# Two scans of a graph network that read their values from PSUM banks

### Which function is being tuned?

```python
h = relu(layernorm(x))
msg = concat([h[dst], h[src] - h[dst]]) @ W0 + b0
x = x + relu(segment_max(msg, dst))          # no edge: 0
h = relu(layernorm(x))
alpha = softmax(concat([proj(h)[src], proj(h)[dst], edge_proj]) @ W_att + b_att, axis=0)
g = gelu(gelu(concat([h[src], h[dst], edge_attr]) @ W1 + b1) @ W2 + b2)
out = x + scatter_add(alpha * (g @ W3 + b3), dst)
```

### What was edited?

In the first stage ScalarE writes the messages with their bias back into bank 4, where the matmuls left them, and the scan reads bank 4; the buffer `m_a` is no longer used there. The next group's message matmuls wait for the scan (`a_max`) instead of the bias (`a_biased`). In the third stage VectorE writes the weighted messages to banks 6 and 7 instead of the SBUF buffer `hd`, and the scan reads them there. Bank 6 held the softmax's sum, so its reciprocal is taken before the first group instead of at the first group's output.

```diff
 def max_a(n):
-    dve.tensor_tensor_scan(run[:, d, :], flags[:, n * GE:(n + 1) * GE], m_a[:, d, :],
+    dve.tensor_tensor_scan(run[:, d, :], flags[:, n * GE:(n + 1) * GE], bank[4][:, :],
                            run[:, 1 - d, GE - 1:GE], ALU.mult, ALU.max).then_inc(a_max, 1)
...
 def weigh(n):
-    dve.tensor_tensor(hd[:, d, :], m_a[:, d, :], bank[d][:, :], ALU.mult).then_inc(c_wm, 1)
+    dve.tensor_tensor(bank[6 + d][:, :], m_a[:, d, :], bank[d][:, :], ALU.mult).then_inc(c_wm, 1)
...
 def sum_c(n):
-    dve.tensor_tensor_scan(run[:, d, :], flags[:, n * GE:(n + 1) * GE], hd[:, d, :],
+    dve.tensor_tensor_scan(run[:, d, :], flags[:, n * GE:(n + 1) * GE], bank[6 + d][:, :],
                            run[:, 1 - d, GE - 1:GE], ALU.mult, ALU.add).then_inc(c_sum, 1)
...
 def add_out(n):
-    if n == 0:
-        dve.wait_ge(s_sum, 1)
-        dve.reciprocal(sm[:, 3:4], bank[6][:, 0:1]).then_inc(s_inv, 1)
-        dve.wait_ge(s_inv, 1)
...
+dve.wait_ge(s_sum, 1)
+dve.reciprocal(sm[:, 3:4], bank[6][:, 0:1]).then_inc(s_inv, 1)
+dve.wait_ge(s_inv, 1)
 in_order(G, [(0, weigh), (1, sum_c), (3, add_out)])
...
 def messages_a(n):
     over(pe, a_relu, n)
-    over(pe, a_biased, n - 1)
+    over(pe, a_max, n - 1)
...
 def bias_a(n):
     over(act, a_msg, n)
-    over(act, a_max, n - 2)
-    act.activation(m_a[:, d, :], bank[4][:, :], ACT.Identity, bias=weight("b0")).then_inc(a_biased, 1)
+    act.activation(bank[4][:, :], bank[4][:, :], ACT.Identity, bias=weight("b0")).then_inc(a_biased, 1)
```

More of the change, by code:

```diff
@@ L1015, in bias_a @@
             def bias_a(n):
-                d = n % 2
                 over(act, a_msg, n)
-                over(act, a_max, n - 2)
-                act.activation(m_a[:, d, :], bank[4][:, :], ACT.Identity, bias=weight("b0")).then_inc(a_biased, 1)
+                act.activation(bank[4][:, :], bank[4][:, :], ACT.Identity, bias=weight("b0")).then_inc(a_biased, 1)
             def norm_y(m):
```

### Where does the old version spend its time?

The page is one execution under the profiler, slowest core; times in us unless marked ns, Lnnn a source line. Parts: engine busy times, 40 slices in busy tenths (PEclk is TensorE's granted clock), DMA queues, the critical chain, the costliest instruction groups (busy, mean ns, idle before and its releaser), DMA issues.

```text
span 1129.2 us, 13838 instructions
## 1 busy us (share of the span) xinstructions
PE 697.7 (62%) x3547; PEld 512.2 (45%) x3547; DVE 744.9 (66%) x2568; ACT 479.6 (42%) x1328; POOL 790.0 (70%) x795
## 2 busy tenths in 40 slices
PE   2357566466466466566259999999974545565520
PEld 1244344344344344344148888888842323333310
DVE  2567777776876876777868878888826544444430
ACT  0434446546546456446147555555553222212200
POOL 5777777777777777773177777777407777777775
PEclk9977768768778788668769999999999876757755
DMA  6545545545645545562224444444502222222210
GB/s 217 150 116 139 162 132 148 164 121 149 166 121 150 163 126 146 161 174 67 71 80 134 133 120 135 134 134 118 165 1 73 74 81 80 83 86 86 86 60 31
DMA packets 114790, 133.66 MB, mean 118 GB/s; under 512 B 17246, under 2 KB 93329, under 8 KB 113798
## 3 DMA queue, kind: packets, MB, share of 16 engines
q1 hardware_dynamic: 89478, 84.56, 25.3%
q0 software_dynamic: 25088, 47.56, 15.0%
q10 hardware_dynamic: 144, 0.63, 0.2%
HBM read 98.00 MB, written 64.16 MB: 144 GB/s over the span
## 4 chain that ended last, share of the span: by engine, by line
POOL 38%; issue 21%; DVE 20%; PE 11%; DMA 8%; SPq 1%; ACT 0%; DVEq 0%; POOLq 0%
POOL out_dram L506 16%; POOL xs L442 12%; POOL xd L442 10%; DVE xn L655 5%; PE bank L855 5%; DMA table<-xs 4%; DVE bst L601 3%; DMA xd<-in_x_dram,idx_dst 3%; DVE hd L793 2%; PE bank L883 2%; DVE newton L612 1%; DVE run L695 1%; PE bank L932 1%; DVE rstd L612 1%; DMA xs<-table,idx_y 1%
## 5 line engine op out<-in xcount | busy, mean ns | idle before, releaser
L506 POOL DMA_INDIRECT out_dram<-aux,idx_out x196 | 210.8, 1075 | 102.4 <-issue 58.5
L442 POOL DMA_INDIRECT xs<-table,idx_y x196 | 185.6, 947 | 99.1 <-issue 56.9
L442 POOL DMA_INDIRECT xs<-in_x_dram,idx_src x196 | 202.1, 1031 | 67.7 <-issue 57.6
L442 POOL DMA_INDIRECT xd<-in_x_dram,idx_dst x196 | 189.9, 969 | 59.7 <-issue 57.3
L855 PE MATMUL bank<-ident,run 128*128 128x128 f32 x392 | 82.4, 348 | 239.1 <-DVE aux L846 120.1
L855 PE MATMUL bank<-ident,xn 128*128 128x128 f32 x784 | 146.1, 333 | 126.0 <-DVE xn L655 122.9
L855 PEld LDWEIGHTS bank<-ident,run 128*128 128x128 f32 x392 | 56.6, 176 | 305.8 <-issue 261.0
L855 PEld LDWEIGHTS bank<-ident,xn 128*128 128x128 f32 x784 | 114.6, 173 | 173.0 <-DVE xn L655 158.0
L601 DVE BATCH_NORM_STATS2 bst<-xs 128x6 f32<-128x128 f32 x392 | 84.3, 277 | 137.9 <-DMA xd<-in_x_dram,idx_dst 129.9
L883 PE MATMUL bank<-key_step,aux 100*128 100x253 f32 x392 | 122.0, 442 | 6.7 <-DVE aux L684 6.7
L655 DVE TENSOR_SCALAR xn<-xs,mean,rstd 128x128 f32<-128x128 f32 x392 | 110.0, 352 | 2.0
(11 more groups left out here) (121 smaller groups left out, 1419.4 us busy)
## 6 DMA issues: line engine op xcount, KB each, us to landing
out_dram<-in_x_dram SPq DMA_DIRECT2D x48, 512.0 KB
table<-xs SPq DMA_DIRECT2D x49, 256.0 KB, 4.5
table<-big SPq DMA_DIRECT2D x49, 256.0 KB, 4.3
xd<-table SPq DMA_DIRECT2D x49, 256.0 KB, 2.9
aux<-in_src_dram SPq DMA_DIRECT2D x49, 200.0 KB
aux<-in_eaT_dram SPq DMA_DIRECT2D x49, 128.0 KB
xs<-in_x_dram,idx_src POOLq DMA_INDIRECT x196, 4.9
xd<-in_x_dram,idx_dst POOLq DMA_INDIRECT x196, 2.6
```

What stands on the lines that cost most here:

```text
L442: pool.indirect_dma_start(tile(buf, u, j), None, source, bass.IndirectOffsetOnAxis(ap=index[:, c:c + 1], axis=0)).then_inc(done[u], 16)
L506: pool.indirect_dma_start(out, bass.IndirectOffsetOnAxis(ap=idx_out[:, c:c + 1], axis=0), tile(aux, u, j), None, bounds_check=last_row, oo ...
```

### How long did it take before?

| | busy, us (share) |
|---|---|
| GpSimd (POOL) | 790.0 (70%) |
| VectorE (DVE) | 744.9 (66%) |
| TensorE (PE) | 697.7 (62%) |
| ScalarE (ACT) | 479.6 (42%) |

### What happened to the run time?

The kernel now needs 2.7% less time.

The changed kernel takes 1097.24 us (median of 10 runs, 1094.28 to 1101.03) against 1128.32 us before (10 runs). The ratio is 0.9733, with a 95% interval of 0.9711 to 0.9755: about 31 us less. The profiled execution took 1096.21 us with a span of 1094.5 us; this single pair of profiles is 34.7 us of span apart, somewhat more than the medians.

The account below looks back on a forecast made before the run. GpSimd was taken to bound both stages that the change touches. The third stage's 18.6 us and the first's come together to about 34 us; 34 - 3 = 31 us less, predicted 1100 us, range 1091 to 1115.

Parts of the forecast that it names:

- The cause: Both remaining scans: a scan holds GpSimd up only when both inputs lie in SBUF; a scatter then takes 1.47 us, the next 0.98.
- GpSimd bounds both stages: First stage's eight gathers and third's four scatters per group: GpSimd hardly waits for anything else; VectorE, TensorE, ScalarE have idle time.
- The third stage's 18.6 us: Third stage: 196 scatters at 980 instead of 1075 ns, 18.6 us less, nearly all in scatters starting under a scan.
- The first stage's 16 us: First stage: of 20.8 us less in the gathers, scans explain about 16; the rest comes from other VectorE work.
- The hold of bank 4: First stage: messages start after the scan; a 4.6 us loop of 10.4 us per group costs nothing in the steady part.
- the strongest way to the other side: First stage: TensorE returns buffers late, each gather group waits 1 us longer, 49 us against 34, about 1145 us; slower 0.07.
- The step that missed: Drained end of the first stage and start of the third: holding bank 4 costs some 3 us.

### Why was the prediction right, and where it was off?

The prediction gave 1100 us with a range of 1091 to 1115, from 1130.4. The time is 1097.24 us against 1128.32 before, ratio 0.9733.

**The cause.** The prediction said that a scan with both inputs in SBUF holds up the gathers and scatters that start under it, and one with a bank as input does not. This is what happened. Before, the longest scatter took 1960 ns and the longest gather of the first stage 1941 ns; after, 1017 and 1372, with unchanged medians of 982 and 944. It was shown in the third stage by an added scan that nothing reads, placed where VectorE waited anyway: with both inputs in SBUF the kernel took 1110.36 us and the scatters 1052 ns on average, with its values in a bank 1098.12 us and 983 ns. For the first stage no such pair was run, but its gathers show it one by one: 44 of them start inside a scan before and after alike, and took 1.28 us on average before, 0.94 after. With the messages made to wait for the scan as in the changed kernel, but the scan still reading SBUF, 44 gathers under it still lost 11.7 us, so the new order of the work is not the cause there. By the runs the third stage gave about 17 us of the gain and the first about 13. The Trainium skill, SBUF — State Buffer, section "Who interferes with whom", has both halves: a VectorE instruction with two SBUF inputs contends with a GpSimd instruction that reads SBUF, and one with at most one SBUF input, outside VectorE's faster two-port modes, does not. These runs agree, if the transfers, whose row numbers lie in SBUF, count as such readers.

**GpSimd bounds both stages.** This step of the prediction stood, since the time it got back became time of the kernel: 34.5 us less busy for 34.7 us less span in the two profiles.

**The third stage's 18.6 us.** This term was sized from the mean of the scatters against an undisturbed one. Their busy time fell by 18.2 us, their stretch by the same. With the third stage alone changed the kernel took 1109.0 us, ratio 0.9851, some 17 us.

**The first stage's 16 us.** This term was scaled up from six long gathers in 130 us. In that same profile the 44 gathers under scans lost 15.0 us, so the reading was sound; the gathers as a whole fell by 17.4 us in the two profiles, since those under other VectorE work also lost less, 4.6 us instead of 7.1. Over the runs the stage gave less than forecast: the rest of the ratio, 0.9851 to 0.9733, is about 13 us. Two further executions whose first-stage scan reads SBUF, with only the third stage changed and with only the hold of bank 4 changed, also have 44 gathers under scans, which lost 12.5 and 11.7 us. How many gathers start under a scan did not vary, but how early in the scan they start did, and a single profile sizes this term only to a few us.

**The hold of bank 4.** The prediction expected that messages wait for the scan and that the four slots of the gathers' buffers absorb it in the steady part. TensorE's wait came, 124.9 us between 60 and 480 us, and GpSimd still had only its 0.3 us between gathers. The loop of scan, four matmuls and bias, put at 4.6 us per group, comes to 1.27 + 2 x (0.88 + 0.83) + 0.67 = 5.4 us with the durations after, still about half of a group's 10.4. With that one wait changed in the kernel before, the kernel took 1128.55 us, ratio 1.0019 (0.9999 to 1.0039). So the strongest way to the other side, 1 us per group and 1145 us, did not happen.

**The step that missed.** The prediction took off 3 us for the hold of bank 4, at the drained end of the first stage and the start of the third. They are not there. The first passage between stages went from 39.5 to 39.1 us, the second from 44.0 to 45.1; the second was 42.2 us with only the third stage changed (845.5 - 803.3) and 45.6 with only the hold changed (849.4 - 803.8), so its 1.1 us is within what such profiles vary by. That the total came out so near is partly luck: a loss of 3 us that did not come stands against a first stage that gave about 13 us where 16 were forecast.

### What carries over to other kernels?

Where GpSimd's indirect transfers set the pace, look at their longest durations beside the median: where a few near twice the median begin inside a VectorE instruction that reads two tiles from SBUF, it is worth trying to give it one of them from PSUM, even if its own duration does not change by that. Count the transfers that start inside the instruction before and after: equal counts with shorter transfers show that the instruction did not just move. Before moving work to an engine with idle time, find the loop it stands in: the same extra scan from a bank cost nothing in one place and 19 us (1116.0 against 1097.24) some instructions earlier. Two variants with equal times have equal causes only if the profile shows the same engine setting the pace in both.

### What did the hardware show beyond the forecast?

**A lead of under 0.1 us decides.** In the kernel before a gather that started at 242.73 us, 0.09 us into a scan of 1.28 us, took 1.94 us and ended 0.75 us after the scan:

```profile
242.64 1.28 DVE L695 TENSOR_TENSOR_SCAN run<-flags,run,m_a 128x512 f32<-128x512 uint8 x1
242.73 1.94 POOL L442 DMA_INDIRECT xs<-in_x_dram,idx_src  x1 [0.30 <-issue]
```

A gather at 252.65 us that was 0.07 us old when a scan began at 252.72 took the usual 0.95:

```profile
252.65 0.95 POOL L442 DMA_INDIRECT xs<-in_x_dram,idx_src  x1 [0.30 <-issue]
252.72 1.27 DVE L695 TENSOR_TENSOR_SCAN run<-flags,run,m_a 128x512 f32<-128x512 uint8 x1
```

Neither was that scan slowed: the scans of the first stage between 180 and 310 us took 1262 to 1279 ns. But a scan can be the one that waits. In the kernel before, three scatters of the third stage start only 0.03 to 0.07 us after a scan; they took the usual 0.98 us, and the scans 1.29, 1.33 and 1.33 instead of 1.28. One of them:

```profile
862.09 1.33 DVE L834 TENSOR_TENSOR_SCAN run<-flags,run,hd 128x512 f32<-128x512 uint8 x1
862.16 0.98 POOL L506 DMA_INDIRECT out_dram<-aux,idx_out  x1 [0.30 <-issue]
```

So with a lead of 0.09 us or more the scan held the transfer up to its own end, and with a lead of 0.07 us or less the transfer went through and the scan waited, by 0.05 us at most. A held gather ended 0.74 to 0.76 us after its scan, a held scatter 0.78 to 0.81, so of their 0.94 and 0.98 us only about the first 0.2 stands before the point at which they are held. That the part held up is the read of the row numbers is a guess that no run here tested.

**Scans were not the only ones.** In the kernel before, 44 gathers of the first stage that start inside a short `tensor_scalar` (L684, 0.47 us, one tile from SBUF) took more than the usual 0.94 us, up to 1.13, and lost 6.4 us together. So two tile inputs are not the only condition under which VectorE holds such a transfer up.

**Banks cost VectorE and ScalarE next to nothing here.** The scan of the first stage took 1267 ns from the bank and 1272 from SBUF, the weighting 696 ns into a bank and 687 into SBUF, and the bias in place 674 ns where it took 696 into SBUF (scan and bias between 60 and 480 us).

**TensorE's matmuls behind the new wait ran slower.** The first message matmul, L897 after and L898 before, went from 711 to 877 ns on average between 60 and 480 us, now behind a wait for the scan of several us, while the turns of `xn` went from 355 to 279 ns and the stage's granted clock from 0.77 to 0.79 (30 to 505 us). With only that wait changed in the kernel before it took 879 ns, so the slowing came with the wait and not with the banks; why, no run here shows. It cost the kernel nothing that the runs show, since GpSimd set the pace.
